# Attention and mixture-of-experts block: paired query blocks for the row maxima, an earlier router chain, a first head over eight banks

## The chip, the cores and the metric

The kernel runs on one core of one Trainium2 chip. The metric is device time in microseconds (us), as the median of several executions. Engines: PE (TensorE), DVE (VectorE), ACT (ScalarE), POOL (GpSimd), SP (SyncE, which issues nearly all DMAs here).

## The reference

Input x is 4 sequences of 2048 tokens of 256 features, in fp32. What is computed:

```python
xn = layernorm(x)
q, k, v = xn @ Wq.T + bq, xn @ Wk.T + bk, xn @ Wv.T + bv        # 16 heads of 16
q_hel = einsum('bshd,hed->bshe', qh, Whel) + bhel               # 64 per head, same for k
qn, kn = l2norm over pairs, then scrambled over the positions   # 32 pairs per token
helical = einsum('bhpsc,bhptc->bhst', qn, kn) / 32
attn = softmax(0.5 * q k / sqrt(16) + 0.5 * helical)
a = (attn @ v) @ Wo.T + bo
gates = top 2 of sqrt(softplus(xn @ routing_W.T + bias)), 8 experts
f = shared_expert(xn) + sum over experts of gate * (silu(xn @ W1 + b1) @ W2 + b2)
out = x + a + f
```

The matmuls are made exact to fp32 by splitting operands into a rounded high part and a low part (type fp32r), so most products appear as two or three matmuls.

## The kernel before

Three blocks run one after the other.

**tokens** handles 16 tiles of 512 tokens. For each tile PE projects q and k (`project_qk(0..3)`, L348), then v and the router's logits (`exact` into `ps_v`), then the second expert layer of the tile before (`second_layer`, L373, L374, L377, with `bias`, L364), and the first expert layer of this tile (L348). Inside the second layer, ahead of its last quarter, stands `turn_gate` (L355), a transpose of this tile's gates, which waits for `gate_ready`. The gates come from a chain over three engines: DVE takes the logits (`take_vr`, L475, L477), forms `absl` (L552), ACT makes `exp` (L300), DVE `one_ex`, `lost`, `inv` (L560 to L563), ACT `Ln` (L303), DVE `softplus` (L569), POOL the square root as a power (`active`, L240), DVE the ranks and gates (L580 to L588). Between the steps of the chain DVE does `low_hid` (L501: low parts of the tile before's hidden rows), `low_qk` (L467: low parts of this tile's q and k) and `means` (L446, L451) of the next tile; ACT does `round_qk` (L273).

**attention** handles 64 heads. Every engine has a queue written out by hand; two heads make one pass of a loop (`pair`), with `s` the slot of a head. A head has two halves g=0 and g=1. In each, PE makes 16 scores (`score`, four matmuls of 512 columns, L854) into three PSUM buffers of two banks (`ps_s`), ACT takes exp of each (L806), then PE weighs v with them (`weigh`, 64 matmuls, L866). Woven in is the preparation of later heads: eight "helical" matmuls per head (`helical`, L881, 512 columns), numbers 4 to 7 (keys) of head n+1 after scores 1, 3, 5 and 7 of half 0 of head n, and numbers 0 to 3 (queries) of head n+2 at the same places of half 1. All of them use one PSUM bank, `ps_h`, so each waits (`hel_out`) until DVE has copied out the one before (`take`, L965). DVE then normalises and splits (L970 to L1007), with ACT's `Ln` and `Exp` (L812, L817) in the middle.

The scores need a shift per query, the maximum over a sample of 128 keys. Before, once half 0's scores are done, PE multiplies each of the 16 blocks of 128 queries (rows 64 to 111 of `rows_b`, loaded to weights) with the sample of 128 keys, which is read straight from `rows_b` (`maxima`, L899): 16 matmuls of 128 columns per head into the spare buffers 1 and 2. DVE reduces them (L1018), PE turns the result after half 1's scores (`turn_maxima`, L907) and DVE splits it (L1030, L1032). The wait for the rows (`rows_in`) stands on PE, at the maxima.

SP's order for head n is: `load_rows` of head n+1 (L722, four transfers, after the output of head n-1 has been stored by L744), `load_src` of the queries of head n+2 (L702, L704), `load_v` (L712), `load_src` of keys and `load_hel_w` (L708), `place` (L732, twelve transfers of the split features into `rows_a` and `rows_b`) and `load_shift` (L740).

The first head runs ahead of the loop, with nothing beside it: all eight helicals go one by one through `ps_h`.

**project** multiplies the heads' output with Wo and adds what `tokens` left (L1201, L1213).

## Time and profile before

| what | value |
|---|---|
| median of 3 runs | 3913.04 us (3907.19 to 3913.25) |
| the profiled execution | 3905.92 us |
| its span, first to last instruction | 3904.1 us |
| mean granted PE clock | 0.986 |
| busy: PE, DVE, ACT, POOL | 96%, 72%, 66%, 3% |
| chain that ended last | 1% to 3% shown, all in `project` |

The page gives each engine's busy time and 40 slices of the span; the granted clock is in tenths of full speed. A matmul's duration is longer than the distance to the next, since matmuls are pipelined: what a stream of them costs is read from the starts. In rows of the timeline, a group of like instructions is merged into one row with a count, and idle time ahead of it stands in brackets with what ended it.

### The profile page before, as it was taken

How to read it: one execution, taken by the hardware profiler on the slowest of the kernel's cores; microseconds unless marked ns; L12 is line 12 of the kernel's file. 1: busy time of each engine (PE TensorE's matmuls, PEld its weight loads, DVE VectorE, ACT ScalarE, POOL GpSimd, SP SyncE). 2: the span in 40 equal slices, each digit the busy share in tenths (PEclk: the TensorE clock that was granted, in tenths of full speed). 3: DMA queues.
4: the chain of work that ended last, by engine and by line, in shares of the span. 5: the costliest groups of instructions: out<-in, count | busy, mean ns of one | idle time of the engine just before them, and what ended most of it. 6: DMA issues, size and time to landing. Idle time of an engine off the chain costs nothing. (4 is left out here: it accounts for less than half of the span.)

```text
span 3904.1 us, 62883 instructions
## 1 busy us (share of the span) xinstructions
PE 3759.5 (96%) x21986; PEld 2699.3 (69%) x21986; DVE 2823.8 (72%) x3688; ACT 2575.6 (66%) x2790; POOL 110.2 (3%) x61
## 2 busy tenths in 40 slices
PE   7999996799999999999999999999999999999986
PEld 6888885566666666666666666666666666666655
DVE  7776765777777777777777777777777777777732
ACT  4454442577777777777777777777777777777750
POOL 1211110000000000000000000000000000000000
PEclk9999997899999999999999999999999999999998
DMA  6645443545444544445555555454454555555418
GB/s 213 197 144 162 145 152 89 119 108 107 107 107 107 107 107 107 107 108 109 110 110 110 110 109 108 107 107 107 107 107 107 110 110 110 109 108 109 106 42 261
DMA packets 289742, 465.28 MB, mean 119 GB/s; under 512 B 66516, under 2 KB 155378, under 8 KB 279290
## 3 DMA queue, kind: packets, MB, share of 16 engines
q1 hardware_dynamic: 281210, 455.79, 50.0%
q10 hardware_dynamic: 8448, 8.39, 0.6%
q8 instruction: 50, 0.82, 0.1%
q14 instruction: 34, 0.28, 0.0%
HBM read 179.49 MB, written 82.18 MB: 67 GB/s over the span
## 5 line engine op out<-in xcount | busy, mean ns | idle before, releaser
L806 ACT ACTIVATE sb_probs<-ps_attention 128x1024 f32<-128x1024 f32 x2048 | 1970.6, 1028 | 800.4 <-PE ps_attention L854 730.6
L854 PE MATMUL ps_attention<-sb_qa,sb_ka 128*128 128x512 f32 x4096 | 1302.7, 399 | 5.9 <-DMA sb_qb<-sb_shift_lo 5.9
L854 PE MATMUL ps_attention<-sb_qb,sb_kb 114*128 114x512 f32 x4096 | 1289.4, 396 | 0.0
L854 PEld LDWEIGHTS ps_attention<-sb_qa,sb_ka 128*128 128x128 f32 x4096 | 767.0, 190 | 281.9 <-issue 112.8
L866 PE MATMUL ps_attention<-sb_probs,sb_v_ones 128*32 128x512 f32 x8192 | 916.2, 593 | 0.0
L854 PEld LDWEIGHTS ps_attention<-sb_qb,sb_kb 114*128 114x128 f32 x4096 | 776.2, 189 | 180.9
L866 PEld LDWEIGHTS ps_attention<-sb_probs,sb_v_ones 128*32 128x32 f32 x8192 | 355.0, 110 | 450.6 <-issue 271.8
L965 DVE COPY sb_q_own<-ps_attention 128x512 f32<-128x512 f32 x128 | 88.0, 688 | 249.7 <-PE ps_attention L881 249.7
L1071 DVE RECIPROCAL sb_o_sum<-sb_o_sum 128x512 f32<-128x512 f32 x64 | 214.6, 3353 | 2.2
L284 ACT ACTIVATE sb_hid<-ps_tokens,sb_b_sb 128x512 f32<-128x512 f32 x144 | 99.3, 690 | 112.5 <-PE ps_tokens L348 109.8
L348 PE MATMUL ps_tokens<-sb_xt_hi,sb_w_hi 128*128 128x512 f32 x416 | 166.7, 401 | 5.5 <-DVE sb_xt_lo L463 2.4
L1018 DVE TENSOR_REDUCE sb_row_max<-ps_attention 128x8 f32<-128x1024 f32 x128 | 150.8, 1220 | 22.3 <-PE ps_attention L899 22.3
L348 PE MATMUL ps_tokens<-sb_xt_lo,sb_w_hi 128*128 128x512 f32 x416 | 164.9, 396 | 0.0
L348 PE MATMUL ps_tokens<-sb_xt_hi,sb_w_lo 128*128 128x512 f32 x416 | 164.8, 396 | 0.0
L373 PE MATMUL ps_tokens<-sb_w_hi,sb_hid_hi 128*128 128x256 f32 x576 | 163.6, 284 | 0.0
L377 PE MATMUL ps_tokens<-sb_w_hi,sb_hid_lo 128*128 128x256 f32 x576 | 162.8, 283 | 0.8 <-DVE sb_hid_lo L501 0.8
L374 PE MATMUL ps_tokens<-sb_w_lo,sb_hid_hi 128*128 128x256 f32 x576 | 162.5, 282 | 0.0
L1030 DVE TENSOR_SCALAR sb_shift_hi<-ps_attention 16x128 fp32r<-16x128 f32 x64 | 17.8, 279 | 185.1 <-PE ps_attention L907 185.1
L965 DVE COPY sb_q_mate<-ps_attention 128x512 f32<-128x512 f32 x128 | 88.5, 692 | 85.7 <-PE ps_attention L881 85.7
L1058 DVE COPY sb_o_sb<-ps_attention 128x512 f32<-128x512 f32 x64 | 44.3, 692 | 141.4 <-PE ps_attention L866 141.4
L881 PE MATMUL ps_attention<-sb_q_src,sb_hel_w 98*128 98x512 f32 x256 | 104.6, 408 | 40.9 <-DMA sb_q_src<-QS 15.9
L899 PEld LDWEIGHTS ps_attention<-sb_kb,sb_qb 48*128 48x128 f32 x1024 | 120.5, 190 | 23.5 <-issue 23.5
(132 smaller groups left out, 4288.5 us busy)
## 6 DMA issues: line engine op xcount, KB each, us to landing
sb_ka<-sb_k_high SPq DMA_DIRECT2D x256, 256.0 KB, 4.3
sb_gate_b<-GS SPq DMA_DIRECT2D x32, 1024.0 KB, 6.3
sb_qa<-sb_q_high SPq DMA_DIRECT2D x128, 256.0 KB, 3.6
sb_qa<-sb_q_low SPq DMA_DIRECT2D x128, 256.0 KB, 4.7
sb_qb<-sb_q_high SPq DMA_DIRECT2D x128, 256.0 KB, 5.3
sb_kb<-sb_k_low SPq DMA_DIRECT2D x128, 256.0 KB, 5.3
sb_q_src<-QS SPq DMA_DIRECT2D x128, 128.0 KB, 5.5
sb_k_src<-KS SPq DMA_DIRECT2D x128, 128.0 KB, 2.5
```

The lines of the kernel that those rows point to most:

```text
L348: mm = pe.matmul(out, lhs[l](c), rhs[r](c), start=(k == 0), stop=(k == len(terms) - 1))
L373: pe.matmul(out, hid_hi[:, e, s * P:(s + 1) * P], w2_hi[:, e, :], start=False, stop=False)
L374: pe.matmul(out, hid_hi[:, e, s * P:(s + 1) * P], w2_lo[:, e, :], start=False, stop=False)
L377: mm = pe.matmul(out, hid_lo[:, e, s * P:(s + 1) * P], w2_hi[:, e, :], start=False, stop=(e == NX - 1))
L806: act.activation(probs[:, tb % GROUP, half * HALF:(half + 1) * HALF], ps_s[:, BUF[k], :], ACT.Exp, scale=0.125).then_inc(exp_done, 1)
L854: mm = pe.matmul(ps_s[:, BUF[k], c * 512:(c + 1) * 512], rows[K][s][0:depth, tb * P:(tb + 1) * P], rows[Q][s][0:depth, at:at + 512], start ...
L866: mm = pe.matmul(ps_o[32 * c:32 * c + 32, :], v_ones[:, s, V_SLOT[tb], :], probs[:, tb % GROUP, c * 512:(c + 1) * 512], start=(tb == 0), s ...
L881: pe.matmul(ps_h, hel_w[:, mine, :], src[w][:, chunk * 512:(chunk + 1) * 512], start=True, stop=True).then_inc(hel_ready, 1)
L899: mm = pe.matmul(ps_s[:, SPARE[part], r * P:(r + 1) * P], q[:, blk * P:(blk + 1) * P], sample, start=True, stop=True)
L965: dve.tensor_copy(dst[:, :].rearrange("p (q i) -> p q i", q=2)[:, :, chunk * 256:(chunk + 1) * 256], ps_h.rearrange("p (i q) -> p q i", q= ...
L1018: dve.tensor_reduce(row_max[:, 0, part * half:(part + 1) * half], ps_s[:, SPARE[part], :].rearrange("p (r t) -> p r t", r=half), AX.X, ALU ...
L1071: dve.reciprocal(o_sum[:, :], o_sum[:, :]).then_inc(o_step, 1)
```

## The change

- **Maxima.** A matmul now has two query blocks in its weights: rows 0 to 47 of `q_src` hold block b and rows 64 to 111 block b+8, and the moving operand `k_sample` (112 rows, 256 columns) holds the key sample twice, on a diagonal, with zeros elsewhere. That makes 8 matmuls of 256 columns per head. For this the two halves in `src` are moved to rows 0 and 64 (GROWS 98 becomes 112, the bias rows lie between), `q_src` has two slots, and DVE fills `k_sample` by two copies of 48x128 (`sample`), placed behind `take(n+1, 5)`. The wait for `rows_in` moves from PE to DVE, in front of these copies. The results lie in three parts: 2 matmuls in `ps_h`, 4 in buffer 1, 2 in buffer 2, with three reduces where two were.
- **Router.** DVE does the chain from `absl` to `softplus` with one `low_hid` at each of three places and no `low_qk` in it; `low_qk(0)` and `(1)` follow behind it, and `low_qk(2)`, `(3)`, `means`, `take_y(0)` and `split_gate` behind the gates. ACT does `Ln` ahead of `round_qk(2)`.
- **First head.** The eight helicals of head 0 go to eight banks, without waits between them. SP starts the first loads after three memsets (`src_set`) and not after all of them. ACT squares (two per operand, and the rough reciprocal root) for head 0. DVE splits the queries and the shift ahead of the keys, `copy_v(0)` comes last, and SP places the shift ahead of the keys. In `place`, the transfers of a high part no longer wait for the low part; this holds for every head.

```diff
-GROWS = 6 * D + 2
+PAR_ROW = 4 * D
+GROWS = PAR_ROW + 3 * D
...
+                        act.activation(ex[:, :, :], absl[:, :, :], ACT.Exp, scale=-1.0).then_inc(exp_ready, 1)
-                        round_qk(t, 2)
                         act.wait_ge(router_step, t * ROUTER_STEPS + 2)
                         act.activation(logs[:, :, :], one_ex[:, :, :], ACT.Ln).then_inc(log_ready, 1)
+                        round_qk(t, 2)
...
+        SAMPLE_PARTS = [(ps_h, 0, 2), (ps_s[:, SPARE[0], :], 2, 4), (ps_s[:, SPARE[1], 0:512], 6, 2)]
...
+                sp.wait_ge(src_set, 1)
+                load_hel_w(0)
+                load_src(0, Q, 0)
+                load_src(0, K, 0)
                 sp.wait_ge(const_ready, 2)
...
                 place(0, 0, Q)
+                load_shift(0, 0)
                 place(0, 0, K)
-                load_shift(0, 0)
...
+                for w in BOTH:
+                    square_first(w)
+                for w in BOTH:
+                    prepare(0, w)
+                    square_rough_first(w)
...
+                        bank, first_blk, blks = SAMPLE_PARTS[part]
+                        for r in range(blks):
+                            blk = first_blk + r
+                            mm = pe.matmul(bank[:, r * 2 * P:(r + 1) * 2 * P], q_src[s][:, blk * P:(blk + 1) * P],
+                                           k_sample[:, :], start=True, stop=True)
...
+                def sample(h, s, uses):
+                    dve.wait_ge(rows_in[s], uses * ROWS_IN)
+                    keys = rows_b[K][s][HX:HX + 3 * D, :].rearrange("r (b t) -> r b t", b=TB)[:, :, 0:P // TB]
+                    for parity in range(2):
+                        r = PAR_ROW * parity
+                        last = dve.tensor_copy(k_sample[r:r + 3 * D, parity * P:(parity + 1) * P].rearrange("r (b t) -> r b t", b=TB), keys)
+                    last.then_inc(sample_ready, 1)
...
                             take(n + 1, 5)
+                            if not every_key:
+                                sample(n + 1, 1 - s, i + 1 + s)
                             ratio(n + 1, Q)
                             take(n + 1, 6)
```

DVE's rows in half 0 of a head inside the loop, before (`take` is L965, `ratio` L990, `newton` L994):

```order
L965 COPY sb_k_own<-ps_attention 128x2x256
L985 ISA
L986 TENSOR_TENSOR sb_q_work<-sb_q_rough 128x1024
L963 REGISTER_ALU
L965 COPY sb_k_mate<-ps_attention 128x2x256
L990 TENSOR_TENSOR sb_q_work<-sb_q_work,sb_q_mate 128x1024
L963 REGISTER_ALU
L965 COPY sb_k_own<-ps_attention 128x2x256
L994 SCALAR_TENSOR_TENSOR sb_q_work<-sb_q_work,sb_q_rough 128x1024
```

and with the change (`take` is L1008, the sample L1057, `ratio` L1033, `newton` L1037):

```order
L1008 COPY sb_k_own<-ps_attention 128x2x256
L1028 ISA
L1029 TENSOR_TENSOR sb_q_work<-sb_q_rough 128x1024
L1006 REGISTER_ALU
L1008 COPY sb_k_mate<-ps_attention 128x2x256
L1053 REGISTER_ALU
L1057 COPY sb_k_sample<-sb_kb 48x128 x2
L1033 TENSOR_TENSOR sb_q_work<-sb_q_work,sb_q_mate 128x1024
L1006 REGISTER_ALU
L1008 COPY sb_k_own<-ps_attention 128x2x256
L1037 SCALAR_TENSOR_TENSOR sb_q_work<-sb_q_work,sb_q_rough 128x1024
```

The two copies, and the wait for the rows in front of them, now stand between the copy of helical 5 and the copy of helical 6.

DVE's rows of the router in a tile of `tokens`, before:

```order
L552 SCALAR_TENSOR_TENSOR sb_absl<-sb_logit 128x32
L501 TENSOR_TENSOR sb_hid_lo<-sb_hid,sb_hid_hi 128x512 x3
L467 SCALAR_TENSOR_TENSOR sb_qk_lo<-ps_tokens,sb_bqk_sb,sb_qk_hi 128x512 x2
L560 TENSOR_SCALAR sb_one_ex<-sb_ex 128x32
L561 SCALAR_TENSOR_TENSOR sb_lost<-sb_one_ex,sb_ex 128x32
L563 RECIPROCAL sb_inv<-sb_one_ex 128x32
L467 SCALAR_TENSOR_TENSOR sb_qk_lo<-ps_tokens,sb_bqk_sb,sb_qk_hi 128x512
L565 TENSOR_SCALAR sb_soft<-sb_logit 128x32
L566 TENSOR_TENSOR sb_lost<-sb_lost,sb_inv 128x32
L568 TENSOR_TENSOR sb_log_soft<-sb_logs,sb_lost 128x32
L569 TENSOR_TENSOR sb_softplus<-sb_log_soft,sb_soft 128x32
```

and with the change:

```order
L553 SCALAR_TENSOR_TENSOR sb_absl<-sb_logit 128x32
L502 TENSOR_TENSOR sb_hid_lo<-sb_hid,sb_hid_hi 128x512
L558 TENSOR_SCALAR sb_one_ex<-sb_ex 128x32
L559 SCALAR_TENSOR_TENSOR sb_lost<-sb_one_ex,sb_ex 128x32
L561 RECIPROCAL sb_inv<-sb_one_ex 128x32
L502 TENSOR_TENSOR sb_hid_lo<-sb_hid,sb_hid_hi 128x512
L564 TENSOR_SCALAR sb_soft<-sb_logit 128x32
L565 TENSOR_TENSOR sb_lost<-sb_lost,sb_inv 128x32
L567 TENSOR_TENSOR sb_log_soft<-sb_logs,sb_lost 128x32
L568 TENSOR_TENSOR sb_softplus<-sb_log_soft,sb_soft 128x32
```

Three `low_qk` and one `low_hid` have left the stretch between `absl` and `softplus`.

## Rows read from the trace of the kernel before

**Rows 1.** Windows: span, busy and count per engine, PE clock, DMA share, GB/s.

```profile
core 0: us, PE busy (x) PEld busy (x) DVE busy (x) ACT busy (x) POOL busy (x), PEclk, DMA share, GB/s
5.00:645.00 640.00, 593.98 (x3680) 530.12 (x3680) 436.34 (x1027) 294.53 (x453) 108.60 (x51) 0.99 0.53 162
645.00:707.60 62.60, 13.72 (x30) 7.06 (x30) 40.64 (x47) 5.07 (x5) 0.00 (x0) 0.50 0.49 104
707.60:3760.00 3052.40, 3052.32 (x17809) 2090.96 (x17810) 2317.47 (x2574) 2254.47 (x2311) 0.00 (x0) 1.00 0.50 108
```

**Rows 2.** Waits of PE: who for whom, us in total, times, longest.

```profile
PE ps_tokens L355 <- DVE sb_gate L588: 22.9, 16, 2.7
```

**Rows 3.** Timeline of PE, two heads: start, duration, row, count, idle ahead.

```profile
1980.56 2.00 PE L899 MATMUL ps_attention<-sb_kb,sb_qb 48*128 48x128 f32 x16
...
2021.02 0.40 PE L881 MATMUL ps_attention<-sb_k_src,sb_hel_w 98*128 98x512 f32 x1
...
2028.82 2.00 PE L899 MATMUL ps_attention<-sb_kb,sb_qb 48*128 48x128 f32 x16
2030.75 7.07 PE L866 MATMUL ps_attention<-sb_probs,sb_v_ones 128*32 128x512 f32 x64
...
2069.28 0.40 PE L881 MATMUL ps_attention<-sb_k_src,sb_hel_w 98*128 98x512 f32 x1
```

**Rows 4.** Timeline of PE, second expert layer: first of 26 matmuls, and what follows.

```profile
299.76 0.28 PE L374 MATMUL ps_tokens<-sb_w_lo,sb_hid_hi 128*128 128x256 f32 x1
...
302.88 0.39 PE L348 MATMUL ps_tokens<-sb_xt_hi,sb_w_hi 128*128 128x512 f32 x1
```

**Rows 5.** Timeline of DVE, the same heads.

```profile
1981.71 2.36 DVE L1018 TENSOR_REDUCE sb_row_max<-ps_attention 128x8 f32<-128x1024 f32 x2 [0.35 <-PE ps_attention L899]
...
1991.91 0.69 DVE L965 COPY sb_q_own<-ps_attention 128x512 f32<-128x512 f32 x1 [3.98 <-PE ps_attention L881]
...
2015.07 0.28 DVE L1037 COPY sb_v_ones<-sb_v_raw 128x256 f32<-128x256 f32 x1
...
2017.26 0.69 DVE L965 COPY sb_k_mate<-ps_attention 128x512 f32<-128x512 f32 x1 [0.17 <-PE ps_attention L881]
2017.87 1.22 DVE L990 TENSOR_TENSOR sb_q_work<-sb_q_work,sb_q_mate 128x1024 f32<-128x1024 f32 x1
2019.36 0.69 DVE L965 COPY sb_k_own<-ps_attention 128x512 f32<-128x512 f32 x1 [0.28 <-PE ps_attention L881]
```

**Rows 6.** SP's last row loads of two heads, and their median time to landing.

```profile
2013.13 0.83 SPq L722 DMA_DIRECT2D sb_kb<-KS  x2
...
2061.73 0.83 SPq L722 DMA_DIRECT2D sb_kb<-KS  x2
...
sb_kb<-KS SPq DMA_DIRECT2D x60, 256.0 KB, 5.8
```

**Rows 7.** Timeline of DVE, POOL and PE, the router of one tile.

```profile
439.12 0.19 DVE L552 SCALAR_TENSOR_TENSOR sb_absl<-sb_logit 128x32 f32<-128x32 f32 x1
...
444.41 0.19 DVE L569 TENSOR_TENSOR sb_softplus<-sb_log_soft,sb_soft 128x32 f32<-128x32 f32 x1
...
450.15 0.43 DVE L580 TENSOR_TENSOR sb_above<-sb_active 128x256 f32<-128x256 f32 x1 [3.15 <-POOL sb_active L240]
...
444.68 5.43 POOL L240 TENSOR_TENSOR sb_active<-sb_softplus,sb_powers 128x32 f32<-128x32 f32 x1 [31.11 <-DVE sb_softplus L569]
...
452.84 1.16 PE L355 MATMUL ps_tokens<-sb_ident,sb_gate 128*128 128x128 f32 x8 [1.30 <-DVE sb_gate L588]
```

**Rows 8.** Timeline of the first head: SP's loads, DVE, PE's first score.

```profile
648.38 0.35 SPq L708 DMA_DIRECT2D sb_hel_w<-WS  x1
...
659.71 0.29 DVE L1037 COPY sb_v_ones<-sb_v_raw 128x256 f32<-128x256 f32 x1 [11.36 <-DMA sb_v_raw<-VS]
...
694.48 1.23 DVE L1007 TENSOR_TENSOR sb_k_low<-sb_k_own,sb_k_high 128x1024 fp32r<-128x1024 f32 x1
...
698.85 1.59 SPq L732 DMA_DIRECT2D sb_kb<-sb_k_low  x2
...
707.68 1.19 PE L854 MATMUL ps_attention<-sb_qa,sb_ka 128*128 128x512 f32 x2 [5.89 <-DMA sb_qb<-sb_shift_lo]
```

More of the change, by code:

```diff
@@ L554, in batch @@
                         if not (first and j == 0):
[L555 to L558 removed]
+                            low_hid(t - 1, j - 1, NX - 3)
                         dve.wait_ge(exp_ready, t + 1)
@@ L563, in batch @@
                         dve.reciprocal(inv[:, :, :], one_ex[:, :, :])
-                        low_qk(t, 2)
+                        if not (first and j == 0):
+                            low_hid(t - 1, j - 1, NX - 2)
                         step(dve.tensor_scalar(soft[:, :, :], logit[:, :, :], 0.0, None, ALU.max))
@@ L569, in batch @@
                         dve.tensor_tensor(softplus[:, :, :], log_soft[:, :, :], soft[:, :, :], ALU.add).then_inc(soft_ready, 1)
-                        low_qk(t, 3)
-                        if more:
-                            dve.wait_ge(x_in[(j + 1) % 4], (b + (j + 1) // 4) * 16 + 16)
-                            means(t + 1, j + 1, (j + 1) % 4)
+                        if not (first and j == 0):
+                            low_hid(t - 1, j - 1, NX - 1)
+                        low_qk(t, 0)
+                        low_qk(t, 1)
                         if first and j == 0:
+                            low_qk(t, 2)
+                            low_qk(t, 3)
                             split_w2()
@@ L590, in batch @@
                         last_gate.then_inc(gate_ready, 1)
+                        if not (first and j == 0):
+                            low_qk(t, 2)
+                            low_qk(t, 3)
+                        if more:
+                            dve.wait_ge(x_in[(j + 1) % 4], (b + (j + 1) // 4) * 16 + 16)
+                            means(t + 1, j + 1, (j + 1) % 4)
+                        if not (first and j == 0):
+                            take_y(t - 1, (j - 1) % 4, 0)
+                            split_gate(t, j)
                         if first:
@@ L728, in place @@
                     sp.wait_ge(high_ready, 2 * n + w + 1)
-                    sp.wait_ge(low_ready, 2 * n + w + 1)
-                    for dst, tile in ((rows_a[w][s][0:HX, :], first), (rows_a[w][s][HX:P, :], second), (rows_b[w][s][0:HX, :], third)):
+                    parts = [(rows_a[w][s][0:HX, :], first), (rows_a[w][s][HX:P, :], second), (rows_b[w][s][0:HX, :], third)]
+                    for dst, tile in sorted(parts, key=lambda part: part[1] is low[w]):
+                        if tile is low[w]:
+                            sp.wait_ge(low_ready, 2 * n + w + 1)
                         for c in range(2):
@@ L958, in _, with take @@
                 dve.memset(v_ones[:, :, :, D:D + 1], 1.0).then_inc(const_ready, 1)
-                def take(h, e):
+                def take(h, e, bank=ps_h):
                     w, chunk, mine = HELICAL[e]
```

171 lines of the change are left out of this document (91 added, 80 removed).

## The prediction

> **What bounds the kernel.** I read the windows by stage first [rows 1]. The 64 heads take 3052.4 us of the span and PE is busy for 3052.3 of them at a granted clock of 1.00, so every nanosecond of PE work that leaves a head shortens the run, and every wait put on PE lengthens it. DVE is busy for 2317 us there and has room. The 16 tiles take 640 us with PE busy for 594. The first head takes 62.6 us with PE busy for 14 at a clock of 0.50: it is a chain of waits. Second, PE's waits: in the tiles nearly all that remains is the wait for the gates, 16 times, 22.9 us in sum [rows 2]. Third, the timelines of one head, one tile and the first head, for what the change puts in place of each.
>
> A measurement of this kernel can tell about 0.2% from no change, 7.8 us. The profiled execution took 3905.9 us, 7.1 below the median of 3913.0. I work out the difference against the former and apply it to the latter.
>
> **Maxima, what PE gains.** The maxima of one head start at 1980.56 and of the next at 2028.82 [rows 3]: a head takes 48.26 us. From the start of the 16 maxima to the first weighing matmul behind them is 30.75 - 28.82 = 1.93 us; 16 starts 115 ns apart account for 1.83 us of it, 0.1 is the change of stream. The new ones have 256 columns and their own weights of 128 columns each. The nearest row of that form is the second expert layer: 26 matmuls in 302.88 - 299.76 = 3.12 us, 120 ns each [rows 4]. Eight make 0.96 us, plus 0.1. Gain: 0.87 us per head. There are 63 such places in the loop: 55 us.
>
> The Trainium skill (TensorE: Matmul & The Clock Gate, section "Back-to-back issue gap") speaks against this: it gives a gap of 134 cycles at 128 columns and 262 at 256, so that 16 small and 8 large matmuls cost nearly the same. By its figures the gain would be an estimated 0.02 us per head, 1.3 us in all. The trace disagrees, with 115 ns at 128 columns against 120 at 256; what each matmul here pays beside its columns is its own load of weights.
>
> **Maxima, what DVE must now do in time.** The two copies of the sample stand between the copy-out of helical 5 and `ratio`, and they wait for the rows of the next head. Before, that wait stood at the maxima, about 10 us later, and never showed. Take the head of [rows 3, 5]. SP issues the last row load as the second of a pair of 0.83 us from 2013.13, so at 2013.6 [rows 6]; its median time to landing is 5.8 us, so the rows are there at 2019.4. DVE is done with helical 5 at 2017.26 + 0.69 = 2017.95 [rows 5]. It will stand for some 1.4 us. All the rest is serial: 0.1 for the semaphore, 0.3 for two copies (between 0.10 and 0.20 each: the copy of 256 elements at 2015.07 holds the queue for 0.20), `ratio` 1.14 until the next can start, copy-out of helical 6 0.69, 0.06 to PE. That gives 2021.7. PE wants helical 7, which needs the bank that this copy frees, at 2021.02 [rows 3]. PE stands 0.7 us, with eight scores queued behind. In the next head the pair of loads is issued at 2061.73, the rows land at 2068.0, the copy-out ends at 2070.3 and helical 7 stood at 2069.28 [rows 3, 6]: 1.0 us. The two heads are the two slots of the loop. Mean 0.85, and 0.05 for the restart of PE's stream: **0.9 us per head**, in 60 heads (in the first ones the loads run earlier), 54 us. The ends: 0.6 if rows land early in their spread and the copies take 0.10, 1.2 if they land late.
>
> The issue of the rows does not move: it hangs on the store behind DVE's `normalise`, which starts from `turn_maxima`, and PE reaches the next half 0 from that same point. Nothing takes the stall back: the scores behind it run at PE's own pace. So the heads gain 55 and lose 54, **1 us gained** in sum.
>
> The rest of this part costs nothing as long as its cover holds. A helical of 112 rows for 98 has the same columns, and two more waits in PE's stream are for exps that ended before. The sample and the third reduce add 0.5 us to DVE per head; DVE waits 0.35 before the maxima and 3.98 in half 1 [rows 5]. `newton` now ends after helical 7, so DVE reaches the maxima about 0.5 us later relative to PE and takes that out of the 3.98 too. Scores 1 and 2 of half 1 wait for the reduces, but the 7 us of weighing lie between [rows 3]. Loads grow by 14 KB in `hel_w`; the DMA share is 0.50 [rows 1].
>
> **Router.** From `absl` (439.12) to the end of `softplus` (444.60) take 5.5 us before [rows 7]. Three `low_qk` at about 0.66 and two of three `low_hid` at 0.6 leave the stretch ahead of the last step but one; the chain becomes ACT's `exp` hidden under a `low_hid`, two further `low_hid` of which one comes only behind `softplus`, and seven small steps at 0.2 to 0.35: about 3.1 us. POOL starts 2.4 us earlier, and so does the gate. PE waited 1.30 us for it [rows 7], so the wait goes and 1.1 us of margin is left. Over the tiles 1 to 15 that is 22.9 - 2.7 = 20.2 us [rows 2]. Late next would be `low_qk(2)`, now some 7 us later at 450.9, but the first expert layer wants its bank only at about 455.8; and the normalised tile, needed for the transposes 5 us after it is ready. In tile 0 there is no second layer: the gate comes 1.7 us earlier, but `low_qk(2)` holds the first layer for 1 us more and `normalise` comes behind `means`, so I book nothing. **20 us gained**, between 17 and 22.
>
> **First head.** SP's first load moves from 648.38 to about 644.6, behind three memsets of about 1.05 each where all of them took until 648.35 before; the first helical with it, by 3.8 us. DVE no longer stands until 659.71 for v [rows 8]; it begins the copies when its memsets end, at about 649.5, and eight in a row take 5 us. The sample then waits for the rows, issued to about 651.3, landed 5.8 later at 657. From there DVE does two sums and floors (3.8), three reduces and `best` (2.5), the queries' five steps (5.7), the shift (0.6) and the keys' five steps (5.7): 18.3 us, each step at 1.22 or 0.69 as in [rows 5], until 675.5. The six squares have gone to ACT (about 1.05 each, beside DVE's waits). Before, the keys' low part ended at 695.71 [rows 8]: 20 us. Then SP had still to issue four high transfers (until 698.85), two low, and the shift, and the first score came at 707.68, 12 us behind the low part. Now the high ones are out earlier and the shift is ahead: low part 675.5, its issue until 679, 5.3 to land, first score at about 684.5. **23 us gained**, between 18 and 27. The copies of helicals 0 to 3 of head 1 then end at 680, ahead of that.
>
> **Sum.** 1 + 20 + 23 = 44 us. Against the profiled execution 3862; as a median of runs 3869.
>
> **The rivals.**
> *The stall does not come.* The rows land within the 0.9 us that DVE's queue has to spare, and PE keeps the 55 us: 3869 - 54 = 3815. For it: PE never waited for rows. Against: the landing times of 60 heads, which put it 1.4 us behind the place where DVE wants them. 10 in 100. Part of it, a stall of 0.3 to 0.6, gives 3833 to 3851: 8 in 100.
> *The stall is larger and eats everything.* If the rows land 0.75 us or more later than now, or helical 7's delay runs into ACT's exps, PE stands 1.75 us per head: 3869 + 51 = 3920, slower. It decides from a stall of 1.6 us. Against: nothing new is queued ahead of the rows. 4 in 100; a stall of 1.4 to 1.6, no change, 3 in 100.
> *Merging saves PE nothing.* Were the cost of a maximum its columns alone, the stall would stand against no gain: 3869 + 54 = 3923, slower. [Rows 3] and [rows 4] speak against it. 2 in 100. It is what the Trainium skill's table of gaps would make of it.
> *Router or first head give back.* A new wait in the tiles, or the loads of the first head as slow as before, takes half of the 43: 3890. 8 in 100.
> The forecast itself: 65 in 100.
>
> **Range.** In the forecast's own case the stall's ends move the time by 18 each way and the other two by 7: 3846 to 3892. Below it lies the partly absorbed stall; I take 3834 to 3893. That leaves out the full escape (10) and the cases at 3905 and above (9). Faster 0.91 (forecast, both escapes, half given back), same 0.03, slower 0.06.
>
> **What the profile would show.** Right: maxima as 8 matmuls in about 1 us; a wait of 0.6 to 1.2 us on helical 7 in nearly every head, released by DVE's copy of helical 6; DVE's `k_sample` waiting about 1.4 us for a DMA; a head of about 48.3 us, as before; no wait of PE for the gates in tiles 1 to 15; the first score at about 684 less the 20 us won in the tiles. Wrong: heads of 47.4 us (no stall), heads over 49 (larger stall), or `k_sample` with no wait.

## The result and the profile after

The changed kernel takes 3897.3 us (median; 3894.55 to 3902.15), the kernel before 3911.8 in the same comparison (3907.19 to 3914.5). The ratio is 0.9962, 95% interval 0.9954 to 0.9970: faster by 14.5 us, where 44 were forecast, and outside the range on its upper side. The profiled execution of the changed kernel took 3899.8 us, its span 3897.7. It lies above its median and the profiled one of before below its own, so the two spans differ by 6.4 us only.

**The heads.** The window that answers to the third of [rows 1], from the first score on and as long as that one (3052.4 us):

```profile
core 0: us, PE busy (x) PEld busy (x) DVE busy (x) ACT busy (x) POOL busy (x), PEclk, DMA share, GB/s
...
684.64:3737.00 3052.36, 2995.38 (x17262) 2029.06 (x17263) 2332.39 (x2758) 2251.52 (x2300) 0.00 (x0) 1.00 0.51 108
```

PE, busy throughout before, now stands for 57.0 us at the same clock. The waits say where; columns are us in total, times, longest. PE's, then DVE's:

```profile
PE ps_attention L920 <- DVE sb_k_own L1008: 57.0, 61, 2.2
...
PE ps_tokens L349 <- DVE sb_logit L478: 14.2, 14, 1.6
```

```profile
DVE sb_k_sample L1057 <- DMA sb_kb<-KS: 111.9, 62, 3.1
DVE sb_hid L498 <- DMA sb_gate_b<-GS: 84.3, 18, 6.5
```

The first row of PE is the stall of the forecast, 57.0 / 61 = 0.93 us, and `k_sample` waits 111.9 / 62 = 1.8 us for the rows of the next head. [Rows 2] have gone. In their place PE waits 14.2 us, in 14 tiles, for the bank of the logits, and DVE waits for the gates' copy `gate_b`, 84.3 us (34.1 before). Two pieces of PE's timeline, of two neighbouring heads:

```profile
2006.98 0.63 PE L888 MATMUL ps_attention<-sb_qb,sb_kb 114*128 114x512 f32 x2
2007.44 1.12 PE L941 MATMUL ps_attention<-sb_k_sample,sb_q_src 112*128 112x256 f32 x8
2008.50 1.92 PE L900 MATMUL ps_attention<-sb_probs,sb_v_ones 128*32 128x512 f32 x16
...
2042.81 0.40 PE L920 MATMUL ps_attention<-sb_k_src,sb_hel_w 112*128 112x512 f32 x1
...
2044.90 0.40 PE L920 MATMUL ps_attention<-sb_k_src,sb_hel_w 112*128 112x512 f32 x1
...
2046.54 0.63 PE L888 MATMUL ps_attention<-sb_qb,sb_kb 114*128 114x512 f32 x2
2048.25 0.50 PE L920 MATMUL ps_attention<-sb_k_src,sb_hel_w 112*128 112x512 f32 x1 [1.08 <-DVE sb_k_own L1008]
2048.59 0.63 PE L888 MATMUL ps_attention<-sb_qa,sb_ka 128*128 128x512 f32 x2
```

The maxima are eight matmuls, and the weighing starts 1.06 us behind their start instead of 1.93 [rows 3]. Helical 7 comes at 2048.25, where the beat of the two ahead of it (2.09 us) has it at 2046.99. DVE of the same head shows why:

```profile
2043.24 0.69 DVE L1008 COPY sb_k_mate<-ps_attention 128x512 f32<-128x512 f32 x1 [0.16 <-PE ps_attention L920]
2045.88 0.46 DVE L1057 CAST sb_k_sample<-sb_kb 48x128 fp32r<-48x128 f32 x2 [1.95 <-DMA sb_kb<-KS]
2046.37 1.23 DVE L1033 TENSOR_TENSOR sb_q_work<-sb_q_work,sb_q_mate 128x1024 f32<-128x1024 f32 x1
2047.51 0.68 DVE L1008 COPY sb_k_own<-ps_attention 128x512 f32<-128x512 f32 x1
```

The two copies of the sample wait 1.95 us for the rows and hold the queue until 2046.37; `ratio` and the copy-out of helical 6, whose bank helical 7 wants, come behind.

**Where the time went.** Every head has one reciprocal on DVE (L1071 before). The first and the last start of that row cut each span in three. Before: 801.0 and 3796.2 of 3904.1, so 2995.2 us between them and 107.9 behind. Between the two PE makes the maxima of 61 of the 64 heads, since those of the first three lie ahead, and all 61 stops on helical 7 stand there too. The row after:

```profile
L1115 DVE RECIPROCAL sb_o_sum<-sb_o_sum x64: 3352/3353/3354, 775.1 to 3783.3; 128x512 f32<-128x512 f32 x64
```

The first is 25.9 us earlier, the part between the two takes 3008.2 us (13.0 more), and the part behind takes 114.4 (6.5 more, with the same code). Inside the first part, the last `turn_gate` starts at 601.1 (604.2 before) and the first score comes at 684.6 (707.7). The first head itself begins with DVE's first memset, before and after:

```profile
641.42 0.91 DVE L954 MEMSET sb_q_src<- 2x1024 f32 x1 [4.07 <-PEq L133]
```

```profile
640.48 0.91 DVE L996 MEMSET sb_q_src<- 32x1024 f32 x1 [4.09 <-PEq L134]
```

Up to there 0.9 us are won, where 20 were forecast for the tiles: of the 3.1 us at the last `turn_gate` 2.2 are lost again in what is left of the last tile (39.4 us to the memset, 37.2 before). From the memset to the first score are 44.2 us, 66.3 before: the first head won 22.1, where 23 were forecast.

**The tiles.** SP's queue in tile 11, before:

```profile
445.92 4.24 SPq L188 DMA_DIRECT2D KS<-sb_qk_hi  x1
450.26 0.63 SPq L188 DMA_DIRECT2D KS<-sb_qk_lo  x1
451.08 0.79 SPq L188 DMA_DIRECT2D KS<-sb_qk_hi  x1
451.98 1.22 SPq L188 DMA_DIRECT2D KS<-sb_qk_lo  x1
454.73 0.30 SPq L197 DMA_DIRECT2D GS<-sb_gate_t  x1
458.11 0.80 SPq L200 DMA_DIRECT2D sb_gate_b<-GS  x2
```

and after:

```profile
447.30 4.25 SPq L189 DMA_DIRECT2D KS<-sb_qk_hi  x1
451.66 0.63 SPq L189 DMA_DIRECT2D KS<-sb_qk_lo  x1
452.48 0.81 SPq L189 DMA_DIRECT2D KS<-sb_qk_hi  x1
453.39 1.20 SPq L189 DMA_DIRECT2D KS<-sb_qk_lo  x1
454.64 1.21 SPq L198 DMA_DIRECT2D GS<-sb_gate_t  x1
459.70 0.80 SPq L201 DMA_DIRECT2D sb_gate_b<-GS  x2
```

with ACT's evacuation of the gates, before and after, and DVE's first use of `gate_b`, after:

```profile
454.11 0.59 ACT L278 ACTIVATE sb_gate_t<-ps_tokens 8x512 f32<-8x512 f32 x1 [9.32 <-PE ps_tokens L355]
```

```profile
452.55 0.59 ACT L279 ACTIVATE sb_gate_t<-ps_tokens 8x512 f32<-8x512 f32 x1 [9.18 <-PE ps_tokens L356]
...
464.66 1.90 DVE L498 TENSOR_TENSOR sb_hid<-sb_hid,sb_gate_b 128x512 f32<-128x512 f32 x3 [5.42 <-DMA sb_gate_b<-GS]
```

The gates are ready at 453.14, but SP issues stores of the keys until 454.6. Before, they were ready at 454.70 (evacuation at 454.11, 0.59), SP had been free since 453.2, and their store went at once. So the change could make the gates earlier, but not their store. The round trip from the start of that store to the loads behind it grew from 3.38 us to 5.06 besides, and DVE, late with the hidden layer, was late with the logits of the next tile.

**The first head**, DVE and PE:

```profile
655.83 0.46 DVE L1057 CAST sb_k_sample<-sb_kb 48x128 fp32r<-48x128 f32 x2 [2.01 <-DMA sb_kb<-KS]
...
673.22 1.23 DVE L1050 TENSOR_TENSOR sb_k_low<-sb_k_own,sb_k_high 128x1024 fp32r<-128x1024 f32 x1
...
684.64 1.19 PE L888 MATMUL ps_attention<-sb_qa,sb_ka 128*128 128x512 f32 x2 [5.39 <-issue]
```

### The profile page after: what moved, and what is told of

The parts are those of the page before. It is cut to its first block and busy times, and to the rows that moved or that the text cites. A ratio compares the mean times of both kernels' runs of the same rounds, so it can differ in the third digit from the quotient of the medians.

```text
span 3897.7 us, 62227 instructions
## 1 busy us (share of the span) xinstructions
PE 3712.9 (95%) x21474; PEld 2648.0 (68%) x21474; DVE 2829.0 (73%) x3875; ACT 2589.7 (66%) x2796; POOL 115.8 (3%) x62
## 5 line engine op out<-in xcount | busy, mean ns | idle before, releaser
L900 PEld LDWEIGHTS ps_attention<-sb_probs,sb_v_ones 128*32 128x32 f32 x8192 | 355.0, 110 | 454.4 <-issue 252.9
L1008 DVE COPY sb_q_own<-ps_attention 128x512 f32<-128x512 f32 x128 | 87.9, 687 | 183.2 <-PE ps_attention L920 183.2
L920 PE MATMUL ps_attention<-sb_k_src,sb_hel_w 112*128 112x512 f32 x256 | 108.2, 425 | 57.0 <-DVE sb_k_own L1008 57.0
L1068 DVE TENSOR_REDUCE sb_row_max<-ps_attention 128x4 f32<-128x512 f32 (+1 forms) x192 | 154.4, 860 | 0.0
L1008 DVE COPY sb_q_mate<-ps_attention 128x512 f32<-128x512 f32 x128 | 88.5, 691 | 84.0 <-PE ps_attention L920 84.0
L498 DVE TENSOR_TENSOR sb_hid<-sb_hid,sb_gate_b 128x512 f32<-128x512 f32 x128 | 84.9, 684 | 84.3 <-DMA sb_gate_b<-GS 84.3
```

Source lines behind the costliest of these rows:

```text
L900: mm = pe.matmul(ps_o[32 * c:32 * c + 32, :], v_ones[:, s, V_SLOT[tb], :], probs[:, tb % GROUP, c * 512:(c + 1) * 512], start=(tb == 0), s ...
L920: pe.matmul(ps_h if out is None else out, hel_w[:, mine, :], src[:, chunk * 512:(chunk + 1) * 512], start=True, stop=True).then_inc(hel_re ...
L1008: dve.tensor_copy(dst[:, :].rearrange("p (q i) -> p q i", q=2)[:, :, chunk * 256:(chunk + 1) * 256], bank.rearrange("p (i q) -> p q i", q= ...
L1068: dve.tensor_reduce(row_max[:, 0, :].rearrange("p (q r) -> p r q", q=2)[:, blk:blk + blks, :], bank.rearrange("p (r q t) -> p r q t", q=2, ...
```

## The experiments

There are three rounds of four kernels, each timed against the kernel before, whose median was 3911.0 to 3913.2 us in them. A difference between two changed kernels is one of medians, mostly from different rounds, and so uncertain by some 2 us more than its ratios say. "The part between" is the time between the first and last reciprocal of a trace.

### The parts alone: r_only, f_only, m_only

r_only takes the new `tokens` into the kernel before and nothing else; of its diff:

```diff
+                        low_qk(t, 0)
+                        low_qk(t, 1)
...
                         last_gate.then_inc(gate_ready, 1)
+                        if not (first and j == 0):
+                            low_qk(t, 2)
+                            low_qk(t, 3)
```

> The kernel before with the router part of the change alone (ACT's and DVE's order in the tiles; heads and first head as before). The theory from the two traces: the wait for the gates is gone, but the low parts of the keys and queries now stand behind the gates on DVE, their stores on SP's queue come ahead of the gates' store, and so the gates return late and the tensor engine waits for the logits' bank instead. It expects the last turn_gate at 600 to 602 us against 604.2 before, a DVE wait for gate_b of about 5 us, and 2 to 5 us off in all: about 3909. Rival 1, what the prediction said: 20 us off, about 3892, the small gain in the joined kernel being an effect of the other parts. Rival 2: the stage before the heads did not matter and the time is that of before, 3912.

Measured: 3909.5 us, ratio 0.9993 (0.9984 to 1.0002). The last `turn_gate` is at 599.9, DVE's waits for `gate_b` are 77.6 us, PE's at the logits' bank 13.4. SP is as in the joined kernel: K stores until 454.4, the gates' store at 454.44 with 1.26 us. The part alone gains 2.4 us, which is not clear of nothing, and 6 at the interval's end: far from 20. It is not the other two parts that make its gain small.

f_only takes only the first head's part (and the order of stores in `place`):

```diff
-                sp.wait_ge(const_ready, 2)
+                sp.wait_ge(src_set, 1)
                 load_hel_w(0)
...
-                    helical(0, e)
+                    helical(0, e, first_banks[e])
...
                 place(0, 0, Q)
-                place(0, 0, K)
                 load_shift(0, 0)
+                place(0, 0, K)
```

> The kernel before with the first-head part alone (source loads ahead of the constants, eight banks for the first helical results, squares in their own order, the shift ahead of the keys). Here the first maxima stand behind all eight takes, which costs nothing since the rows they read come later. The theory: first score 20 us earlier, as in the traces (20.0 from the last turn_gate), nothing given back in the 62 heads behind: 3891 to 3893. Rival: an earlier start shifts the two-head pipeline and half is given back, 3900 to 3903.

Measured: 3886.3 us, ratio 0.9941 (0.9927 to 0.9954), 25.7 us faster, some 5 more than expected. Its first score stands at 683.82, 78.2 us behind its last `turn_gate` (605.59), against 103.5 before and 83.5 in the joined kernel. The part between is 2995.2 us, as before: nothing is given back. The 5.3 us to the joined kernel fall in two. Here DVE's first memset comes 37.2 us behind the last `turn_gate`, as before:

```profile
642.77 0.91 DVE L973 MEMSET sb_q_src<- 2x1024 f32 x1 [4.08 <-PEq L133]
```

The joined kernel needs 39.4: these 2.2 us are the last tile's, whose gates come back late. From the memset to the first score are 41.1 us here and 44.2 there. These 3.1 us belong to the maxima, for m_only has 3.2 more than the kernel before on the same stretch (69.5 and 66.3): a third source to set ahead of SP's first load (three memsets at a distance of 1.07 us for two), and the sample's wait of 2.01 us, shown above, with its copies.

m_only is the change with the other two parts undone:

```diff
-                            mm = pe.matmul(ps_s[:, SPARE[part], r * P:(r + 1) * P], q[:, blk * P:(blk + 1) * P], sample,
-                                           start=True, stop=True)
+                            mm = pe.matmul(bank[:, r * 2 * P:(r + 1) * 2 * P], q_src[s][:, blk * P:(blk + 1) * P],
+                                           k_sample[:, :], start=True, stop=True)
...
                             take(n + 1, 5)
+                            if not every_key:
+                                sample(n + 1, 1 - s, i + 1 + s)
                             ratio(n + 1, Q)
```

> The change with its router and first-head parts undone: the maxima part alone. The theory from the two traces: the tensor engine saves 0.87 us a head and stops for 0.9 to 1.05 us a head ahead of the seventh helical, because the copy of the sample stands ahead of two takes and waits for the rows of the next head; the 61 heads cost 0 to 10 us and the first head's maxima a little: 3912 to 3924. Rival 1: the heads' +10 us came from the joining (the earlier start), and alone the part costs nothing: 3911 to 3913. Rival 2: the tail's +6 us belongs to this part too (its scratch arrays lie elsewhere), and then 3918 to 3930.

Measured: 3922.3 us, ratio 1.0027 (1.0016 to 1.0037), 10.4 us **slower** than before. The part between is 3003.8 us, 8.6 more than before, and the wait on helical 7 is there (57.4 us in its row, of which 52.5 in 61 heads within that part). The three alone sum to -2.4 - 25.7 + 10.4 = -17.7; the joined kernel has -14.5, with 3 to 5 us of interval to either side on each of them. So they add up within what was measured, and the loss in the heads is the maxima's own.

### The copy of the sample later: late_sample, mid_sample, m_late

late_sample moves one block of the changed kernel on DVE:

```diff
                             take(n + 1, 5)
-                            if not every_key:
-                                sample(n + 1, 1 - s, i + 1 + s)
                             ratio(n + 1, Q)
                             take(n + 1, 6)
                             newton(n + 1, Q)
                             take(n + 1, 7)
+                            if not every_key:
+                                sample(n + 1, 1 - s, i + 1 + s)
```

> The whole change with one block moved: the copy of the sample on DVE stands behind the next head's last take (take 7) instead of behind take 5. The theory (the copy's wait for the rows holds takes 6 and 7 back, and the tensor engine's helical 7 with them): the tensor engine's wait there, 57 us over the span, goes, the heads' period falls from 48.4 to 47.3 to 47.5 us, and the time is 3897 less 50 to 60: 3837 to 3847. Rival 1 (the period is set by the exponentials or by DVE, and the tensor engine only waits in another place): 3885 to 3897. Rival 2 (the maxima now wait for the copy instead, and their wait is as long): 3897, or over it by up to 20.

Measured: 3825.6 us, ratio 0.9784 (0.977 to 0.9797): 71.7 us under the joined kernel, where 50 to 60 were expected. DVE of one head:

```profile
2014.25 0.69 DVE L1008 COPY sb_k_own<-ps_attention 128x512 f32<-128x512 f32 x1 [0.28 <-PE ps_attention L920]
2014.86 1.22 DVE L1037 SCALAR_TENSOR_TENSOR sb_q_work<-sb_q_work,sb_q_rough 128x1024 f32<-128x1024 f32 x1
2016.35 0.69 DVE L1008 COPY sb_k_mate<-ps_attention 128x512 f32<-128x512 f32 x1 [0.28 <-PE ps_attention L920]
2017.07 0.46 DVE L1057 CAST sb_k_sample<-sb_kb 48x128 fp32r<-48x128 f32 x2
```

The copy waits for nothing: by then the rows have landed. The copy-outs wait for PE (0.28) and not PE for them, and `L920 <- sb_k_own` is gone from PE's waits. The part between falls to 2934.6 us. The maxima of two neighbouring heads now start 47.26 us apart, 48.26 in [rows 3]:

```profile
1976.36 1.12 PE L941 MATMUL ps_attention<-sb_k_sample,sb_q_src 112*128 112x256 f32 x8
...
2023.62 1.12 PE L941 MATMUL ps_attention<-sb_k_sample,sb_q_src 112*128 112x256 f32 x8
```

mid_sample puts the same block between `take(n + 1, 6)` and `newton`.

> The whole change with the copy of the sample on DVE one take later: behind take 6 instead of behind take 5 (the kernel with it behind take 7 took 3825.6). The theory (what costs is that take 6, and with it the tensor engine's helical 7, waits for the rows): take 6 comes at its time, the copy then waits for under 0.5 us and take 7 is hardly late, so nearly all is won: 3824 to 3832. Rival 1 (every us that DVE waits for the rows goes into the period, wherever it waits): half is won, 3855 to 3870. Rival 2 (the gain of the later copy was that of the maxima's or the norm's new place on DVE): 3885 to 3897.

Measured: 3826.6 us, ratio 0.9779 (0.9765 to 0.9792); the part between is 2934.6 us again. One copy-out further is as good as two. Rival 1's time is excluded, but its rule is not tested by this run, for DVE waits for the rows only twice here, 2.0 us in all: one copy-out later they have landed. Against the rule speaks the joined kernel itself, where DVE waits 1.8 us a head and a head gets 1.1 to 1.2 us longer. That the copy-out behind the wait, and helical 7 behind that, set this price is read from the timelines; in no run does DVE wait with nothing urgent behind.

m_late is m_only with the same move.

> The maxima part alone (router and first head as before), with the sample's copy behind take 7. The theory: the merged maxima save 0.87 us a head on the tensor engine, some 55 us over the heads, and once the copy holds nothing back all of it reaches the end, with the 0.15 to 0.3 us a head of the former stall's restart on top of what the part alone took: 3922 less 60 to 75, or 3847 to 3862, and 50 to 65 below the kernel before. Rival 1: the later copy's gain needs the earlier start of the joined kernel, and here 3870 or more. Rival 2: the merging saves nothing and the gain was another's: within 5 us of 3912.

Measured: 3853.9 us, ratio 0.9853 (0.9838 to 0.9868), 59.3 us under the kernel before and 68.4 under m_only; the part between is once more 2934.6. The maxima part is worth 60.6 us over the 61 heads (2995.2 - 2934.6), without the other two parts as with them.

### The router's queue: qk_early, gates_first

qk_early is the joined kernel with one move on DVE:

```diff
+                        low_qk(t, 2)
+                        low_qk(t, 3)
                         if first and j == 0:
-                            low_qk(t, 2)
-                            low_qk(t, 3)
                             split_w2()
```

(and without them behind the gates).

> The whole change with one move undone in DVE's order of the tiles: the low parts of the last two blocks of queries and keys (low_qk 2 and 3) stand ahead of the wait for the active experts instead of behind the gates, in the 4.00 us that DVE spends idle there. Theory 1, that this order makes the gates' return late: the DVE wait for gate_b falls from 5.4 to about 1.5 us, the tensor engine's wait at the logits' bank (14.2 us in all) goes, and the time is 8 to 15 us below 3897: 3882 to 3889. Theory 2, that SP's queue does it whatever DVE's order (the store of the keys' high part holds SP for 4.25 us in the traces before and after, from 447.3 to 451.55, and its low part is ready at 451.15, before SP asks for it): nothing is gained, 3894 to 3898, the store of the gates starts at 454.6 as now.

Measured: 3895.5 us, ratio 0.9959 (0.9946 to 0.9973), the joined kernel's. DVE waits 84.5 us for `gate_b`, as now. SP holds the K store for 4.23 us again and starts the gates' store at 455.79, right behind the last K store; the tile stands a little later in this trace. Theory 1, that DVE's order makes the gates late, falls.

gates_first leaves every engine's order alone and moves the gates on SP:

```diff
                         for m in range(4):
+                            if m == 2:
+                                gates(t, first and j == 0)
                             dst = a["QS"] if m < 2 else a["KS"]
...
-                        sp.wait_ge(gate_t_out, t + 1)
...
-                        sp.dma_start(a["GS"], gate_t[:, :]).then_inc(gate_out, 16)
-                        sp.wait_ge(gate_out, (t + 1) * 16)
```

where `gates` holds the lines taken out, the two loads of `gate_b` too.

> The whole change with SP's queue of the tiles reordered: the gates' store and the two loads of gate_b stand ahead of the four stores of the keys instead of behind them; no engine's order is changed. Theory 2 (SP's queue holds the gates: they are ready at 453.14, their store starts at 454.64 and takes 1.21): the store starts at 453.2 and takes 0.3, gate_b lands 2.5 to 3 us earlier, DVE's wait for it falls from 5.4 to under 3.5, the tensor engine's 14.2 us at the logits' bank go down to under 4, and the time is 3882 to 3889. Rival 1: the stores of the keys and of the tile's output and the load of the next tokens, now some 4 us later, hold the next tile back, and nothing or less is gained: 3893 to 3905. Theory 1 (DVE's order): as now, 3894 to 3898.

Measured: 3870.3 us, ratio 0.9897 (0.9882 to 0.9912), 27.0 us under the joined kernel, about twice what was expected. In the traces the first reciprocal comes 23.9 us earlier (751.2 for 775.1); the stall in the heads and the last part of the kernel, which vary by themselves from trace to trace (below), come on top. SP of one tile:

```profile
471.91 0.29 SPq L165 DMA_DIRECT2D GS<-sb_gate_t  x1
473.39 0.80 SPq L168 DMA_DIRECT2D sb_gate_b<-GS  x2
...
476.23 0.61 SPq L201 DMA_DIRECT2D KS<-sb_qk_lo  x1
476.88 4.97 SPq L148 DMA_DIRECT2D PART<-sb_y  x1
```

and DVE's wait for the copy, over the whole span:

```profile
DVE sb_hid L502 <- DMA sb_gate_b<-GS: 1.3, 5, 0.3
```

The evacuation of these gates ends at 471.89 (471.30, 0.59); their store starts with it, and the loads follow 1.48 us later instead of 5.06. PE's waits at the logits' bank are gone and the last `turn_gate` is at 579.2, 25.0 us before the kernel before's. The hold of SP did not go: it moved behind the gates, where nobody waits for it. In two tiles it is one issue, the store of `y` (4.97 us here), in most others it is split between the last K store and the store of `y` (2.87 and 2.08 in the tile before). I had expected 8 to 15 us, since I reckoned only the 14.2 us of that wait. From 60 to 575 us, all within the tiles, PE is busy for 512.97 us in gates_first and for 497.82 in the joined kernel: 15.2 us of idle time are gone in 13.6 tiles. They hold a stop of 5.67 us at the jump of the tile loop, 2.04 in gates_first and 1.94 before, which I had not counted. The way from the last `turn_gate` to the first memset is back at 37.1 us, 2.3 less. What the stops of the tiles cost beyond their rows, as in the heads (below), was not measured; a remainder of a few us is open. No run has SP's new order with the old order of DVE and ACT, so how much of the gain would come without the router's chain is not shown.

The Trainium skill (DMA: Bandwidth & Descriptors, section "Issuing engines are not separate DMA queues") says that issuing from several engines saves only the sequencer's own time, usually small beside the transfer. Three of SP's four K stores fit that, with 0.63 to 1.20 us of issue; the first does not, with 4.25. Together they take from 447.30 to 454.59, and moving these seven microseconds of a tile behind the gates was worth 23 to 27 us over the 16 tiles.

The same page (section "Latency and other measured facts") puts most of a DMA's fixed time in the memory's receipt, longer under load. The trace agrees in direction: the same store of the gates comes back after 1.48 us with no K stores ahead, after 3.38 with them ahead and a pause of 1.5 between, after 5.06 right behind them. The store's own issue is 0.9 us of the last step; no run separates the receipt from the data of the K stores ahead.

### Both, and the first head: late_gates, best

late_gates has the edits of late_sample and gates_first.

> The two edits together: the sample's copy behind take 7, and the gates ahead of the keys' stores on SP. They lie in different stages, so their effects should add: 3825.6 less what the reordered queue gives, by theory 2 3811 to 3818, by its rivals 3822 to 3834. If it is the first it is the fastest kernel of the study.

Measured: 3802.8 us, ratio 0.9723 (0.971 to 0.9737): 22.8 under late_sample, and 8 under the lower end of what was expected (3811), as gates_first had been. The first reciprocal comes 23.8 us earlier than there. The part between is 2934.6 us.

best adds two moves for the first head:

```diff
-                for src in (*q_src, k_src):
+                for src in (q_src[0], k_src, q_src[1]):
                     last = dve.memset(src[2 * D:PAR_ROW, :].bitcast(F32), 1.0)
-                last.then_inc(src_set, 1)
+                    if src is not q_src[0]:
+                        last.then_inc(src_set, 1)
...
-                if not every_key:
-                    sample(0, 0, 1)
                 for w in BOTH:
                     add_squares(0, w)
                     floor_norm(0, w)
+                    if w == Q and not every_key:
+                        sample(0, 0, 1)
```

SP waits for the second signal ahead of the loads of head 1.

> The two edits (3802.8) with the first head mended too: the memset of the third source stands behind the signal that the first loads wait for (1.08 us), and the first head's copy of the sample behind the norm of the queries (its wait for the rows was 2.01 us). The theory: the first score comes 2.5 to 3.1 us earlier and the time is 3799 to 3801. Rival: the first head's chain is set by the loads of its rows and by SP's stores, and the time is as before, 3802 to 3804.

Measured: 3796.3 us, ratio 0.9705 (0.9692 to 0.9718), the fastest kernel here, 3.0% under the one before. Its two rows:

```profile
578.38 1.05 PE L360 MATMUL ps_tokens<-sb_ident,sb_gate 128*128 128x128 f32 x8
...
657.74 1.19 PE L893 MATMUL ps_attention<-sb_qa,sb_ka 128*128 128x512 f32 x2 [5.39 <-issue]
```

From the last `turn_gate` to the first score are 79.4 us against 81.0 in late_gates (577.92 to 658.96). So the two moves bring 1.7 us in the trace, not 2.5 to 3.1; the sample had waited only 1.50 us in late_gates and waits 0.39 here. The intervals of the two kernels overlap: the step from 3802.8 to 3796.3 is not shown to be theirs.

### The same kernels again: before_again, after_again

> The kernel before, unchanged, for a second trace. If the last part of the kernel (project, from the last weigh to the end) varies by itself, it takes 103 to 110 us here and not the 103.1 of the first trace again; if it belongs to the kernel's layout of scratch arrays, it is 102.5 to 103.7. The heads' period is 48.25 us in either case, and the last turn_gate at 603 to 606.

> The changed kernel, unchanged, for a second trace. The same question: the last part takes 104 to 110 us if it varies by itself, 109 to 110 if it belongs to the kernel. The heads' mean period is 48.3 to 48.5 us, the tiles' last turn_gate at 599 to 602.

The row of the reciprocal in the second trace of before, then of the joined kernel:

```profile
L1071 DVE RECIPROCAL sb_o_sum<-sb_o_sum x64: 3352/3353/3354, 802.1 to 3797.3; 128x512 f32<-128x512 f32 x64
```

```profile
L1115 DVE RECIPROCAL sb_o_sum<-sb_o_sum x64: 3352/3354/3355, 779.3 to 3784.8; 128x512 f32<-128x512 f32 x64
```

Before again: one run of 3909.8 us, 2995.2 between, 110.7 behind (span 3908.0); the last `turn_gate` at 605.22. After again: 3899.0 us, 3005.5 between, 112.1 behind (span 3896.9); the last `turn_gate` at 605.09, later than the 599 to 602 expected. The part behind the last reciprocal, 107.9 and 114.4 in the first pair, is 110.7 and 112.1 in the second: up by 2.8 in one kernel and down by 2.3 in the other. Over all fourteen traces it is 107.9 to 116.5, in no order that follows the edits. The 6.5 us of the first pair are thus mostly that part's own spread. The tiles spread too: the last `turn_gate` is at 601.1 and 605.1 in the joined kernel, at 604.2 and 605.2 in the one before. So the gain there may be nothing.

All traces by the reciprocal. The first three columns of numbers add up to the span of the profiled execution; the time is the median (one run in the rows marked 1):

| kernel | first | between | behind | time |
|---|---|---|---|---|
| before | 801.0 | 2995.2 | 107.9 | 3911.8 |
| before_again | 802.1 | 2995.2 | 110.7 | 3909.8 (1) |
| after | 775.1 | 3008.2 | 114.4 | 3897.3 |
| after_again | 779.3 | 3005.5 | 112.1 | 3899.0 (1) |
| r_only | 797.9 | 2995.2 | 110.2 | 3909.5 |
| f_only | 776.3 | 2995.2 | 112.6 | 3886.3 |
| m_only | 803.4 | 3003.8 | 112.4 | 3922.3 |
| m_late | 803.1 | 2934.6 | 110.7 | 3853.9 |
| late_sample | 773.4 | 2934.6 | 111.4 | 3825.6 |
| mid_sample | 776.1 | 2934.6 | 114.2 | 3826.6 |
| qk_early | 775.6 | 3004.6 | 112.2 | 3895.5 |
| gates_first | 751.2 | 3003.7 | 110.4 | 3870.3 |
| late_gates | 749.6 | 2934.6 | 116.5 | 3802.8 |
| best | 749.0 | 2934.6 | 110.5 | 3796.3 |

Wherever PE waits for nobody in the heads the part between is the same to a tenth, 2995.2 with the old maxima and 2934.6 with the new; with the stall it spreads from 3003.7 to 3008.2 (3003.8 in m_only).

## Why the prediction was wrong, point by point

**Maxima, what PE gains: right, a little low.** 0.87 us a head were booked for 63 heads, and 60.6 us came in 61 of them once the stall was away: 0.99 each. From the first maximum to the weighing are 1.06 us for 1.93 (2007.44 to 2008.50), which is the forecast's term. The rest is nearly all ahead of it. The first maximum now starts 0.46 us behind the last pair of scores (2006.98 to 2007.44), where it was 0.56 (2028.26 to 2028.82, the maxima of [rows 3]):

```profile
2028.26 0.63 PE L854 MATMUL ps_attention<-sb_qb,sb_kb 114*128 114x512 f32 x2
```

Why that gap was longer is open.

The table of gaps in the Trainium skill (TensorE: Matmul & The Clock Gate, section "Back-to-back issue gap") is given there for an isolated matmul, and the forecast held it against a stream with weight loads. Used so, the merging would save 1.3 us in all; m_late shows 60.6.

**Maxima, the stall: mechanism right, price too low.** Place, releaser and head count are the forecast's. The price is not, though PE's wait row seems to say so with 0.93 us a time for 0.9. Taking the stall away is worth 3008.2 - 2934.6 = 73.6 us in the first trace, 70.9 in the second, and 69.1 in gates_first, where PE's wait row has 57.0, 54.2 and 52.4. That is each time 16.6 or 16.7 more, 0.27 for each of the 61 stops. So a stop costs 1.21, 1.16 and 1.13 us.

The forecast had worked out 0.85 as a delay of helical 7's start, and in the timeline shown above that delay is 1.26 for a row of 1.08. Over all 61 stops its mean is 1.10, 1.05 and 1.02 us in the three traces, against rows of 0.93, 0.89 and 0.86. The difference lies in how idle time is counted: a matmul's row lasts 0.40 us while the next starts 0.24 behind it, so at a stop 0.16 of overlap is lost that no wait row shows. The score behind the helical then follows by 0.34 instead of 0.23 to 0.24, which is 0.10 more, where 0.05 were booked for the restart of PE's stream. The two together are the 0.27.

So two terms were mis-sized. The delay of 0.85 was 1.02 to 1.10: the two copies hold DVE's queue for 0.49 us (2045.88 to 2046.37), not 0.3, and they stand in the chain in full. The wait for the rows was nearly right: 1.7 to 1.8 us, where the forecast's two heads give 1.4 and 1.8. The restart of 0.05 was 0.10. Against a gain of 0.99 for 0.87 that leaves a loss of 13.0 and 10.3 us in the two traces, where 55 - 54 = 1 of gain was booked. It was a difference of two large terms that nearly cancel, and an error of 0.2 to 0.3 us in a stop, in a head of 48, turned its sign. That the row of 0.93 agrees with the 0.9 is luck.

The Trainium skill (TensorE: Matmul & The Clock Gate, section "Step-by-step: what each phase is for") has the drain of one matmul overlap the fill of the next, and a lone one pay for it. The trace agrees in kind: 0.40 us for one and 0.24 from start to start.

**The prediction's own range** for the stall (0.6 to 1.2) ended where the true price lies, 1.13 to 1.21. The range in the forecast's own case is also a little narrow by its own terms: 18 and 7 to either side of 3869 give 3844 to 3894, not 3846 to 3892; the time lies outside both. The rival "the stall is larger and eats everything" had this direction, and was made to begin only at 1.6.

**Router: the step that failed most.** "So the wait goes", and it did: [rows 2] are gone. "20 us gained" did not follow, for 2.4 came with the part alone, 0.9 by the two first traces at the end of the tiles, and neither is clear of the spread. The list of what is late next named `low_qk(2)` and the normalised tile, both on DVE, and left out the gates' way through SP: their store stands behind four stores of the keys, and that queue came free only 1.5 us before the gates were ready. qk_early excludes DVE's order as the cause, gates_first shows the queue to be it. With the queue reordered the last `turn_gate` comes 25.0 us earlier than before, more than the 20 booked. The rival "router or first head give back" named a new wait in the tiles at half of the 43, without a place.

**First head: right in its chain.** The part alone gives 25.7, and the first head of the joined kernel won 22.1, for 23. The wait for rows stands where the forecast had it (655.83, forecast 657), the low part of the keys at 673.22 + 1.23 = 674.5 (forecast 675.5). The forecast had the third memset and the sample in this chain; f_only, without them, does it in 3.1 us less. The 20.0 us that are left when one counts from the last `turn_gate` hold 2.2 of the last tile as well, which are the router's.

**The tail: booked at nothing, and rightly**; its 6.5 us in the first pair of traces are mostly spread.

In sum, by the medians of the parts alone: the router missed by 20 - 2.4 = 17.6 us, the maxima by 1 + 10.4 = 11.4, and the first head by 23 - 25.7 = -2.7 (the 10.4 of m_only hold 3.2 of the first head). That is 26.3 of the 29.5 between the 44 forecast and the 14.5 measured; the other 3 are inside the intervals.

## What to carry to other kernels

When a step is moved so that its result is ready earlier, follow that result through every queue on its way, the one that only issues DMAs too: the gain ends where the queue comes free, and here moving the gates up in SP's queue was worth 23 to 27 us where the reordered engines had brought 2. An instruction that waits for a transfer belongs behind everything on its engine that the bound engine needs: the same copy one or two copy-outs later was worth 71 to 72 us. Price a stop on a pipelined PE from the starts of its matmuls and not from the wait row (here 0.27 us more each), and where a forecast is the difference of two large terms, give it the uncertainty of both.

## What was unexpected in the hardware

SP's issue of the first K store holds its queue for 4.2 to 5.0 us in all 16 tiles, before and after (4.24 and 4.25 in the tile shown, 4.23 in qk_early), while the three K stores behind it take 0.63 to 1.22 in the tile shown. With the gates ahead of the K stores the hold moves on to the last K store and the store of `y`. Which condition sets it was not tried. The gates' store itself takes 1.21 to 1.27 us of SP's time right behind the K stores and 0.29 to 0.30 away from them. The last part of the kernel spreads over 8.6 us from run to run, more than the difference of the first two traces.
